# Second layer's experts gated in one stage with weights loaded early, and a new order of the last attention's value products

## The diff under test

The second layer's gates, experts and statistics become one stage. The weights and the gate bias are loaded during the attention in front. The gate's choice takes the largest probability with one instruction for each tile. The gates are turned, stored to DRAM, and spread from there over all 128 partitions, chunk by chunk (the first in four pieces); GpSimd multiplies the hidden rows by them. The second product then sums all eight experts and the bias in one bank, with tokens along the columns; the sum is turned back, added to the tokens, and its statistics are taken, chunk by chunk, by VectorE. TensorE makes up to 11 hidden units ahead. In the last attention the 17 value products of a head keep their shapes and go in turns over four groups of result rows instead of mostly two. Semaphores and the bodies of the removed functions are cut.

```diff
@@ the second layer's experts @@
-def experts(pr, name, ne, width, glu, nb=None):
...
+def l1_experts(pr):
     nc, d = pr.nc, pr.d
+    NE = 8
+    ROWS = NE + 1
+    HID, GATED, AHEAD = 12, 3, 11
+    UNITS = NC * NE
+    PIECES = 4
+    TURN_AFTER = {5: 0, 9: 1, **{8 * (k - 1) + 5: k for k in range(2, NC)}}
+    m1 = pr.m1
+    pr.stage.extend((m1.stored, m1.spread0))
     with ExitStack() as ctx:
+        w1, b1, w2, b2, gt = m1.w1, m1.b1, m1.w2, m1.b2, m1.gt
+        gb = [m1.gb0, pr.sb(ctx, "gates_by_unit1", [P, NE, CW])]
+        st = Statistics(pr, ctx, pr.X)
+        hid = pr.sb(ctx, "hidden", [P, HID, CW])
+        hidg = pr.sb(ctx, "hidden_gated", [P, GATED, CW])
+        yt = pr.sb(ctx, "y_turned", [P, 2, CW])
+        prob, left, best = (pr.sb(ctx, n, [P, NT, NE]) for n in ("gate_prob", "gate_left", "gate_best"))
+        gm, gsum, grec = (pr.sb(ctx, n, [P, NT]) for n in ("gate_max", "gate_sum", "gate_rec"))
+        gs = pr.sb(ctx, "gates_of_tile", [P, NT, ROWS])
...
+        spread = [m1.spread0, pr.sem(ctx, "gates_spread1")]
+        first_spread = [pr.sem(ctx, f"first_gates_spread{i}") for i in range(PIECES)]
...
+        def h_ps(n):
+            return pr.ps[:, n % 4]
+        def y_ps(k):
+            return pr.ps[:, 4 + k % 2]
+        back_ps = pr.ps[:, 6]
+        turn_ps = pr.ps[0:ROWS, 7]
         with nc.Block() as block:
             @block.sync
             def _(sp):
+                for k in range(NC):
+                    sp.wait_ge(gates_kept, k + 1)
+                    sp.dma_start(pr.gates_dram[0:NE, k * CW:(k + 1) * CW], gt[0:NE, k * CW:(k + 1) * CW])\
+                        .then_inc(m1.stored, 16)
+                    sp.wait_ge(m1.stored, (k + 1) * 16)
+                    if k == 0:
+                        for i in range(PIECES):
+                            e = slice(i * NE // PIECES, (i + 1) * NE // PIECES)
+                            sp.dma_start(gb[0][:, e], pr.gates_dram[e, 0:CW].unsqueeze(0)
+                                         .broadcast_to([P, NE // PIECES, CW])).then_inc(first_spread[i], 16)
+                        continue
+                    if k >= 2:
+                        sp.wait_ge(gated, (k - 1) * NE)
+                    sp.dma_start(gb[k % 2][:], pr.gates_dram[0:NE, k * CW:(k + 1) * CW].unsqueeze(0)
+                                 .broadcast_to([P, NE, CW])).then_inc(spread[k % 2], 16)
             @block.gpsimd
             def _(pool):
+                for n in range(UNITS):
+                    k = n // NE
+                    if k == 0:
+                        pool.wait_ge(first_spread[n * PIECES // NE], 16)
+                    else:
+                        pool.wait_ge(spread[k % 2], (k + 1) // 2 * 16)
+                    pool.wait_ge(gelu_done, n + 1)
+                    if n >= GATED:
+                        pool.wait_ge(y_part, n - GATED + 1)
+                    pool.tensor_tensor(hidg[:, n % GATED], hid[:, n % HID], gb[k % 2][:, n % NE], ALU.mult)\
+                        .then_inc(gated, 1)
             @block.vector
             def _(v):
+                def add(k):
+                    v.wait_ge(y_back, k + 1)
+                    x = pr.X[:, k * CH:(k + 1) * CH, :]
+                    v.tensor_tensor(x, x, back_ps.rearrange("p (t d) -> p t d", d=D), ALU.add).then_inc(x_added, 1)
+                def probabilities():
+                    c = Chain(v, gate_steps)
+                    lg = pr.logits[:, :, 0:NE]
+                    v.memset(gs[:], 1.0).then_inc(gates_ready, 1)
+                    c.link(v.tensor_tensor(prob[:], lg, pr.m1_bias[:].unsqueeze(1).broadcast_to([P, NT, NE]), ALU.add))
+                    c.link(v.reduce_max(gm[:], prob[:], AX))
+                    v.tensor_tensor(prob[:], prob[:], bc(gm[:], NE), ALU.subtract).then_inc(gate_shifted, 1)
+                    c.link(v.memset(best[:], -1.0))
+                    v.wait_ge(gate_exped, 1)
+                    c.link(v.reduce_sum(gsum[:], prob[:], AX))
+                    c.link(v.reciprocal(grec[:], gsum[:]))
+                    c.link(v.tensor_tensor(prob[:], prob[:], bc(grec[:], NE), ALU.mult))
+                    c.link(v.reduce_max(best[:, :, 0], prob[:], AX))
+                    v.wait_ge(gates_ready, 1)
+                    return c
+                def choose(c, tiles):
+                    for t in tiles:
+                        c.step(v.match_replace(left[:, t], best[:, t], prob[:, t], 0.0))
+                    c.wait()
+                    s = slice(tiles[0], tiles[-1] + 1)
+                    v.tensor_tensor(gs[:, s, 0:NE], prob[:, s], left[:, s], ALU.subtract).then_inc(gates_ready, 1)
+                c = probabilities()
+                choose(c, range(CH))
+                choose(c, range(CH, NT))
+                st.prepare(v)
+                for k in range(NC):
+                    add(k)
+                    v.wait_ge(x_added, k + 1)
+                    st.take(v, k)
+                    st.aggregate(v, k)
+                st.finish(v)
             @block.scalar
             def _(act):
+                act.wait_ge(gate_shifted, 1)
+                nc.scalar.activation(prob[:], prob[:], ACT.Exp).then_inc(gate_exped, 1)
                 nc.scalar.preload_act_table(ACT.Gelu)
+                def keep_gates(k):
+                    act.wait_ge(gates_turned, k + 1)
+                    nc.scalar.activation(gt[:, k * CW:(k + 1) * CW], turn_ps, ACT.Copy).then_inc(gates_kept, 1)
+                def keep(k):
+                    act.wait_ge(y_sum, k + 1)
+                    if k >= 2:
+                        act.wait_ge(y_back, k - 1)
+                    nc.scalar.activation(yt[:, k % 2], y_ps(k), ACT.Copy).then_inc(y_kept, 1)
+                for n in range(UNITS):
+                    act.wait_ge(h_sum, n + 1)
+                    if n >= HID:
+                        act.wait_ge(gated, n - HID + 1)
+                    nc.scalar.activation(hid[:, n % HID], h_ps(n), ACT.Gelu, bias=b1[:, n % NE, 0:1])\
+                        .then_inc(gelu_done, 1)
+                    if n + 2 in TURN_AFTER:
+                        keep_gates(TURN_AFTER[n + 2])
+                    if n >= AHEAD and (n - AHEAD) % NE == 2 and n - AHEAD > NE:
+                        keep((n - AHEAD) // NE - 1)
+                for k in range((UNITS - 1 - AHEAD - 2) // NE, NC):
+                    keep(k)
+                nc.scalar.preload_act_table(ACT.Sqrt)
+                st.root(nc.scalar)
             @block.tensor
             def _(pe):
+                def first(n):
+                    if n >= 4:
+                        pe.wait_ge(gelu_done, n - 3)
+                    pe.matmul(h_ps(n), w1[:, n % NE], pr.xt[:, n // NE * CW:(n // NE + 1) * CW], start=True, stop=True)\
+                        .then_inc(h_sum, 1)
+                def second(n):
+                    k = n // NE
+                    pe.wait_ge(gated, n + 1)
+                    if n % NE == 0 and k >= 2:
+                        pe.wait_ge(y_kept, k - 1)
+                    pe.matmul(y_ps(k), w2[:, n % NE], hidg[:, n % GATED], start=n % NE == 0, stop=False)\
+                        .then_inc(y_part, 1)
+                def sum_biases(k):
+                    pe.wait_ge(gates_kept, k + 1)
+                    pe.matmul(y_ps(k), b2[:], gt[:, k * CW:(k + 1) * CW], start=False, stop=True).then_inc(y_sum, 1)
+                def turn_back(k):
+                    pe.wait_ge(y_kept, k + 1)
+                    if k:
+                        pe.wait_ge(x_added, k)
                     for t in range(CH):
+                        mm = pe.transpose(back_ps[:, t * P:(t + 1) * P], yt[:, k % 2, t * P:(t + 1) * P], pr.idf[:])
+                    mm.then_inc(y_back, 1)
+                def turn_gates(k):
+                    pe.wait_ge(gates_ready, 2 if k == 0 else 3)
+                    if k:
+                        pe.wait_ge(gates_kept, k)
                     for t in range(CH):
+                        mm = pe.transpose(turn_ps[:, t * P:(t + 1) * P], gs[:, k * CH + t], pr.idf[:])
+                    mm.then_inc(gates_turned, 1)
+                def ahead(n):
+                    first(n)
+                    if n in TURN_AFTER:
+                        turn_gates(TURN_AFTER[n])
+                for n in range(AHEAD):
+                    ahead(n)
+                for n in range(UNITS):
+                    if n + AHEAD < UNITS:
+                        ahead(n + AHEAD)
+                    second(n)
+                    if n % NE == NE - 1:
+                        sum_biases(n // NE)
+                    if n % NE == 4 and n > NE:
+                        turn_back(n // NE - 1)
+                turn_back(NC - 1)
 def l2_experts(pr):
@@ -1864,6 +1854,7 @@
         pt = pr.sb(ctx, "prob_turned", [P, 2, CH, 2, P])
         ot = pr.sb(ctx, "out_turned", [P, 2, CW])
         loaded = pr.sem(ctx, "weights_loaded")
+        experts_loaded = pr.sem(ctx, "experts_loaded")
```

(165 more changed lines are left out.)

## The program it belongs to

```python
logits = x_flat @ Wg + bg
probs = softmax(logits)                       # 8 experts
assignments = argmax(probs)
h = gelu(einsum('nd,edh->neh', x_flat, W1) + b1)     # all 128 wide
eo = einsum('neh,ehd->ned', h, W2) + b2
out = probs[assignments] * eo[assignments]
```

```python
out_w = softmax(where(band, q @ k.T / sqrt(8), -1e30)) @ v        # banded, 256 keys a window
A = (q2 @ k2.T) * tril;  out_l = (q2 @ S + A @ v2) / (q2 @ z + A.sum(-1))   # by chunks of 128
```

## Baseline

| | |
|---|---|
| median of three runs | 2873.22 us |
| the profiled execution | 2869.81 us |
| its span in the profile | 2868.1 us |
| TensorE busy | 2369.9 us (83%) |
| VectorE busy | 1762.3 us (61%) |
| ScalarE busy | 1007.3 us (35%) |
| GpSimd busy | 1319.4 us (46%) |
| 1295 to 1437 us (the experts): TensorE busy, granted clock | 131.37 us, 0.93 |
| 2344 to 2700 us (the last attention): TensorE busy, granted clock | 353.04 us, 1.00 |

### Profiler output for the unedited kernel

How to read it: one execution, slowest core, us unless ns; L and a number is a source line. 1 busy time by engine, 2 the same in 40 slices (tenths; PEclk the granted TensorE clock), 3 DMA queues, 4 the chain that set the end, 5 groups by cost and what they waited for, 6 DMA issues and landing times. The chain is left out here.

```text
span 2868.1 us, 54499 instructions
## 1 busy us (share of the span) xinstructions
PE 2369.9 (83%) x15993; PEld 1392.6 (49%) x15993; DVE 1762.3 (61%) x4403; ACT 1007.3 (35%) x1757; POOL 1319.4 (46%) x1823
## 2 busy tenths in 40 slices
PE   3585999999899993678958889999969969999667
PEld 1253444343444431455736665444426647777435
DVE  5896666676666664544556664333238768888551
ACT  2232444444444441223412222222223335555322
POOL 3546888888888872000011112344425644444331
PEclk9796999999999996798979999999978989999879
DMA  1251111111111115100012002536202234444330
GB/s 65 63 120 36 40 47 39 47 43 43 44 41 47 39 39 164 51 0 15 0 71 56 1 1 56 104 65 107 55 13 68 84 109 149 152 152 149 123 106 29
DMA packets 117293, 188.80 MB, mean 66 GB/s; under 512 B 13571, under 2 KB 41274, under 8 KB 116694
## 3 DMA queue, kind: packets, MB, share of 16 engines
q1 hardware_dynamic: 110590, 177.00, 21.8%
q10 hardware_dynamic: 6624, 10.82, 1.3%
HBM read 131.04 MB, written 56.74 MB: 65 GB/s over the span
## 5 line engine op out<-in xcount | busy, mean ns | idle before, releaser
L797 POOL TENSOR_SCALAR one_hot<-places,slot 128x256 bf16<-128x256 f32 x512 | 460.8, 920 | 13.4 <-POOL slot L794 13.4
L885 DVE CUSTOM_DVE_ANT_0 masked_scores<-banks,band_mask 128x384 bf16<-128x384 f32 (+1 forms) x512 | 253.9, 523 | 193.9 <-PE banks L992 148.8
L1733 DVE SCALAR_TENSOR_TENSOR hidden<-banks,m_b,gelu 128x512 f32<-128x512 f32 x120 | 90.1, 751 | 218.4 <-ACT gelu L1774 218.4
L1774 ACT ACTIVATE gelu<-banks,m_b 128x512 f32<-128x512 f32 x136 | 93.4, 687 | 262.5 <-PE banks L1790 262.5
L3102 ACT ACTIVATE p_windowed<-banks 128x512 f32<-128x512 f32 (+1 forms) x256 | 145.8, 570 | 98.8 <-PE banks L3172 81.5
L1049 PE MATMUL banks<-p_local,v_banded 128*32 128x384 f32 (+2 forms) x1280 | 176.5, 405 | 0.0
L3026 POOL TENSOR_SCALAR_AFFINE_SELECT p_windowed<-p_windowed 128x512 f32<-128x512 f32 x128 | 81.2, 635 | 204.5 <-ACT p_windowed L3102 204.5
L992 PE MATMUL banks<-k_stack,q_stack 72*128 72x384 bf16 (+1 forms) x512 | 143.9, 322 | 26.1 <-DVE q_stack L903 26.1
L890 DVE TENSOR_REDUCE maxima<-banks 128x2 f32<-128x512 f32 x256 | 158.7, 682 | 0.3 <-PE banks L999 0.2
L940 ACT ACTIVATE p_local<-banks 128x768 f32<-128x768 f32 x128 | 96.9, 808 | 164.0 <-PE banks L1032 164.0
L1719 POOL TENSOR_TENSOR hidden_gated<-hidden,m_gates_by_unit 128x512 f32<-128x512 f32 x60 | 75.8, 1264 | 152.7 <-DVE hidden L1733 147.4
(11 more groups left out here) (453 smaller groups left out, 5668.3 us busy)
## 6 DMA issues: line engine op xcount, KB each, us to landing
head_sums<-sums SPq DMA_DIRECT2D x128, 256.0 KB, 2.0
q_stack<-q_parts SPq DMA_DIRECT2D x128, 144.0 KB
k_stack<-k_parts SPq DMA_DIRECT2D x128, 144.0 KB
m_gates_by_unit<-turned_gates SPq DMA_DIRECT2D x4, 3840.0 KB, 25.5
gates_by_unit<-turned_gates SPq DMA_DIRECT2D x4, 3840.0 KB, 25.6
value_sums<-head_sums SPq DMA_DIRECT2D x40, 256.0 KB, 4.6
inverses<-inverse_denominators ACTq DMA_DIRECT2D x40, 256.0 KB, 4.9
q_linear<-q_parts SPq DMA_DIRECT2D x64, 144.0 KB
```

The source lines that it names most:

```text
L797: ins = pool.tensor_scalar(hot[u][:, t], places[:], slot8[:, t:t + 1], None, ALU.is_equal)
L885: v.tensor_tensor_reduce(out=seen[:, t, lo:hi], in0=query_ps(G_LOC[t])[:, lo:hi], in1=mask[:, lo:hi], scale=1.0, scalar=LOW, op0=ALU.add, ...
```

## Measured

Faster: a run takes 0.98% less time than it did.

The kernel after took 2844.26 us, the median of five runs (2839.75 to 2848.92); the kernel before took 2873.22 us beside it (2864.38 to 2877.24). The ratio is 0.9902, with a 95% interval of 0.9881 to 0.9922, so the gain is 28 us, between 22 and 34 us. The prediction was 2853 us, between 2838 and 2863 us.

A forecast was written before the change was run, and what follows sets the result against it. TensorE was taken to limit the experts' stage and VectorE's loop the last attention. Products and turns (133 us), entry, gate waits and end sum to 151 us from 170.4, gaining 19 us; the order adds 0 to 4: 2853 us (2838 to 2863).

The forecast's parts named there:

- The experts' stretch: Second layer, from the attention's last VectorE work to the statistics' last reciprocal: predicted 151 us, a gain of 19 us.
- 133 us of products and turns: Experts' stretch: 64 units at 1.75 us, 112 us, plus 21 us for bias products and turning gates and sums.
- 2 us to enter: Start of the experts' stretch: about 2 us to enter the stage.
- two waits of 5 us for spread gates: Experts' stretch: TensorE waits 5 us for the first gates and about 5 us for the second chunk's.
- 6 us at the end: End of the experts' stretch: 6 us added to the products and turns.
- TensorE is the limit: Experts' stretch: TensorE's two products per unit keep their size, so 64 x 1.75 = 112 us stay.
- The new order: Last attention's value products in a new order: claimed to gain 0 to 4 us, with nothing lost.
- VectorE closes the loop: Last attention: VectorE's maxima never wait; it waits only 0.86 us per head for the turned maxima.
- TensorE's wait of 0.19 us before the turn of the maxima is slack: Last attention: TensorE waits 0.19 us per head for VectorE, so quicker value products only lengthen that wait.
- a forecast gain of 20 us: Whole kernel: predicted 2853 us, against 2873.22 us measured before; chance of faster 0.91.

## Looking back

### Why the prediction was right, and where its terms were off

The main cause of the gain is that the second layer's choice of gates, weight load and statistics no longer stand in series with TensorE. From the end of the second attention to the end of the statistics the kernel took 170.4 us before and 148.3 us after, 22 us less. TensorE's first and last products of the experts before:

```profile
1302.45 3.78 PE L1605 MATMUL banks<-xn_turned,w 128*128 128x512 f32 x4 [21.16 <-DMA b<-in_m_b]
...
1433.67 2.16 PE L1617 MATMUL banks<-w,hidden 128*128 128x128 f32 x16
```

Before, the first product came 19.9 us after the attention's end, 12.7 us up to the end of the choice (3.8 us of it a wait for the gate bias) and some 7 us for the load; 133.4 us passed from the first product to the last, and 17.1 us lay behind. After, the three are 0.9, 143.2 and 4.2 us. So 19.0 us were gained in front and 12.9 us behind, and 9.8 us were lost in between, where TensorE now waits 8.9 us for spread gates. Two of the three pieces have runs of their own: with the statistics put back in a stage of their own the stretch was 13.4 us longer than after, and with the weights loaded at the stage's start 6.0 us longer. No run puts the choice of gates back alone; its share is read from the two traces. TensorE's own work didn't shrink: it was busy 131.4 us in the experts before, and is busy 134.8 us in the whole stretch now.

**The experts' stretch, forecast at 151 us: right, at 148.3 us.** The forecast was 133 us of products and turns, 2 us to enter, two waits of 5 us for spread gates, and 6 us at the end. Measured were 0.9 us to enter, 143.2 us from the first product to the last of which 8.9 us are the two waits (4.1 and 4.8 us), so 134.3 us of work, and 4.2 us at the end. That TensorE is the limit held too: behind the waits it was busy 97.9 of 98.1 us. The waits stand where they were expected: the second chunk's gates queue behind the first's, and a chunk's 2048 KB take 14.0 us to land. With the gates not spread and left out of the products, the stretch was 134.1 us, 14.2 us less, and the kernel some 10 us quicker by the ratios. So the way the gates travel costs more than the waits alone, though 1.7 us of the 14.2 us stand in the first twelve products, which need no gate: in the stretch of the first wait and the ramp in front of it the granted clock was 0.83, around the second it was 0.67, each a mixture of the levels of 1.2 and 2.4 GHz with TensorE idle in the wait, and behind them it was 1.00, the upper level throughout. These are the rows of stretches (start to end: us; busy of TensorE, its weight loads, VectorE, ScalarE, GpSimd; granted clock; DMA share, GB/s) of the kernel after:

```profile
1286.00:1306.00 20.00, 14.96 (x33) 6.48 (x34) 8.36 (x77) 10.06 (x16) 1.78 (x2) 0.83 0.35 57
...
1321.80:1332.00 10.20, 5.44 (x10) 2.35 (x10) 0.00 (x0) 0.69 (x1) 4.93 (x4) 0.67 0.71 150
1332.00:1430.10 98.10, 97.88 (x256) 41.88 (x255) 13.58 (x63) 34.86 (x56) 65.52 (x52) 1.00 0.52 121
```

**The new order, forecast at 0 to 4 us: the mechanism was half right, the term too small.** The forecast said that VectorE closes the loop and that TensorE's wait of 0.19 us before the turn of the maxima is slack, so that quicker products bring next to nothing. The new order alone, on the kernel before, took 6 us off (3 to 9 us), and the period of a head, from one copy of turned maxima to the next, fell from 5.66 to 5.53 us. The step that failed is reading the named releaser as the one that ended the wait. Before the change, VectorE's maxima and TensorE's weight loads at the turn stood so:

```profile
2504.80 0.20 DVE L3063 SCALAR_TENSOR_TENSOR max_rows<-maxima,max_rows 128x8 bf16<-128x8 f32 x1
```

```profile
2504.64 0.34 PEld L3191 LDWEIGHTS banks<-a_linear,v_linear 128*32 128x32 f32 x6
2505.17 0.50 PEld L3152 LDWEIGHTS banks<-ident_b,max_rows 128*98 128x98 bf16 x8 [0.20 <-DVE max_rows L3063]
```

The maxima were ready at 2505.00 us, yet the turn's first weights loaded at 2505.17 us; the last value products were still running, to 2505.25 us by the model. With the new order the maxima are ready at 2484.06 us and the load starts at 2484.11 us:

```profile
2483.86 0.20 DVE L2992 SCALAR_TENSOR_TENSOR max_rows<-maxima,max_rows 128x8 bf16<-128x8 f32 x1
```

```profile
2483.23 0.55 PEld L3124 LDWEIGHTS banks<-p_windowed,v_windowed 128*32 128x32 f32 x6
2484.11 0.50 PEld L3081 LDWEIGHTS banks<-ident_b,max_rows 128*98 128x98 bf16 x8 [0.33 <-DVE max_rows L2992]
```

So of the old wait of 0.20 us some 0.12 us was the products' tail, and only the rest, 0.02 us up to the maxima and the 0.05 us that the load follows them by with the new order, was VectorE's. The products themselves took 1.92 us a head instead of 2.19 us, and 0.13 of these 0.27 us reached the period. The Trainium skill's page TensorEngine Tiling (Array Packing), section Key Properties, says that narrow tiles run independently and that a change of tiling mode drains the engine; the late load behind 32-column products agrees with that, at 0.12 us a head. Beyond the tail the forecast held: with one more product left out on top of the new order the period stayed at 5.53 us and TensorE's wait grew from 0.33 to 0.55 us.

**What the forecast didn't have: 12 us given back in a stage that the change doesn't touch.** The change made VectorE's program shorter, and the loop over the third attention's batches came to lie elsewhere. VectorE then stood 3.5 and 1.5 us at each of three turns, the stretch of that attention went from 289.2 to 300.9 us, and one instruction fetch queue (q14) carried 54 packets in the whole program instead of 38. The trace has them where VectorE stands. This is the queue's line for the kernel after from 1516.2 to 1521.8 us, the first turn's two waits, and from 1443.5 to 1745.2 us, that attention; then for the kernel before over that attention, from 1462.6 to 1752.5 us:

```profile
q14 instruction: 2, 0.02, 1.2%
...
q14 instruction: 19, 0.16, 0.2%
```

```profile
q14 instruction: 3, 0.02, 0.0%
```

With 16 idle instructions of VectorE put in front, and nothing else, the waits went, the stretch was 287.7 us, the queue carried 39 packets, and the kernel took 2837.7 us instead of 2844.26 us (12 us by the two ratios to the kernel before). The Trainium skill's page Runtime: NRT & Kernel Launch, section Instruction fetch mechanics, says that a taken branch whose target isn't in the current window of two pages stalls for a fetch; the packets inside the waits agree, while no row shows which pages the loop lies in.

**The sum.** The profiled executions lie 21.6 us apart. The stretch of the second layer's experts is 22.1 us shorter in the kernel after, and the last attention 9.0 us (384.7 to 375.7 us), more than the 6 us that the order alone took off; the third attention is 11.7 us longer. Another 4.4 us (198.8 to 194.4 us) lie between the third layer's experts and the last attention, where no line of the code differs. Whether the change does this is open: four variants of the kernel after took 194.2 to 195.6 us there, but the one without the spread, with the same lines, took 198.0 us. TensorE was busy with the same 704 products for 152.5 us there before, 152.4 us without the spread, and 149.2 us after, at a granted clock of 0.82, 0.82 and 0.83; why it differs the runs don't show. What is left is 3.5 us lost ahead of the experts and some 1 us gained elsewhere, less than the 9 to 13 us by which each kernel's times vary. The medians are 28 us apart by the ratio (22 to 34), as the profiled execution was 3 us quicker than the median before and 4 us slower after. That a forecast gain of 20 us came out near the time is thus partly luck: the order was worth more than was given to it, the loop of the third attention, which the forecast didn't have, lost 12 us, and some 4 us came from a stretch whose lines didn't change.

### What to carry to other kernels

Before a stage's layout is judged, list what stands in series in front of and behind its busiest engine: here 32 us of gate choice, weight load and statistics moved beside the products, 10 us of it came back, mostly as waits for the gates' longer way, and nothing came from less work on TensorE. A wait's named releaser is the last one that the profile can see, so its end must be compared with the waiter's start: here a gap of 0.17 us, where 0.05 us is usual, held the waiter's own tail. After a change, measure the stages that were not touched as well, and if one with a loop has new waits for "issue", move its code by a few instructions before the change itself is blamed.

### What the runs showed of the hardware

A loop's place in an engine's program is worth microseconds: the same loop of VectorE took 289.2, 287.3, 288.5 and 287.7 us of its stretch in four kernels with 38 to 40 packets in the fetch queue, and 298.8 to 300.9 us in four kernels with 54 or 55, about 4 us for each of three turns.

A store of a few rows lands late when it is issued behind large transfers: the second chunk's gates were stored from 1301.15 us, behind four pieces of 512 KB, and the spread that waits for that store was issued at 1312.55 us, 11.4 us later. The first chunk's store, with no such transfers in front, was issued at 1296.48 us and its spread at 1297.94 us, 1.5 us later.
